# Output stores of the feed-forward passes on two DMA queues instead of one

## What was changed

Of a group's four output stores the first two (partitions 0 to 63) stay on the queue of the loads. The last two (partitions 64 to 127) are issued by ScalarE at the end of `mixed(n)`, after it has waited for its own four evictions of the group. Both halves still signal the same semaphore of the output slot, so what waits for the slot is as before. It holds for all 32 groups of both passes.

```diff
             def store_rows(n):
                 sp.wait_ge(s["o_out"], EIGHT + (n + 1) * Q)
                 out = dst[n * Q * P:(n + 1) * Q * P, :].rearrange("(q r p) c -> q p r c", q=Q, r=Q)
-                for q in range(Q):
+                for q in range(Q // 2):
                     sp.dma_start(out[q], out_rows(n)[q * TPR:(q + 1) * TPR, :, :]).then_inc(stored[out_slot(n)], 16)
...
                     A.activation(out_rows(n)[:, r, :], banks_of(n)[r][:, :], ACT.Identity,
                                  bias=ms_off[:, r, n:n + 1]).then_inc(s["o_out"], 1)
+                act.wait_ge(s["o_out"], EIGHT + (n + 1) * Q)
+                out = dst[n * Q * P:(n + 1) * Q * P, :].rearrange("(q r p) c -> q p r c", q=Q, r=Q)
+                for q in range(Q // 2, Q):
+                    act.dma_start(out[q], out_rows(n)[q * TPR:(q + 1) * TPR, :, :]).then_inc(stored[out_slot(n)], 16)
```

## What the kernel has to compute

```python
def _L0_ffn_ref(x, W_res, W_pre, W_post, H_res_base, H_pre_base, H_post_base, gate, W_branch):
    ...
    x_norm = x * jax.lax.rsqrt(jnp.mean(x * x, axis=-1, keepdims=True) + RMS_EPS)
    H_res_logits = (x_norm @ W_res.T).reshape(B, T, n, n) + H_res_base
    H_pre_logits = x_norm @ W_pre.T + H_pre_base
    H_post_logits = x_norm @ W_post.T + H_post_base
    H_res = sinkhorn_log(H_res_logits)          # 50 iterations
    ...
    H_res = (1.0 - g) * I + g * H_res
    x_streams = x.reshape(B, T, n, C)
    x_pre = jnp.einsum('btnc,btn->btc', x_streams, H_pre)
    y = x_pre @ W_branch
    x_mixed = jnp.einsum('btij,btjc->btic', H_res, x_streams)
    y_distributed = jnp.einsum('btc,btn->btnc', y, H_post)
    return (x_mixed + y_distributed).reshape(B, T, nC)

x = x + 0.5 * _L0_ffn_ref(_layernorm(x, axis=-1), ...)
x = x + _L0_attn_ref(_layernorm(x, axis=-1), ...)
x = x + 0.5 * _L0_ffn_ref(_layernorm(x, axis=-1), ...)
```

## Baseline

| | |
|---|---|
| median of 3 runs | 3871.27 us (3859.86 to 3875.84) |
| the profiled execution, its own time | 3873.82 us |
| its span | 3872.0 us |
| granted TensorE clock, mean | 0.955 |
| PE, DVE, ACT, POOL busy | 91%, 87%, 69%, 69% |
| DMA queues q1, q10: share of 16 engines | 32.7%, 5.7% |

### Its profile

The page is one execution under the profiler, slowest core; times in us unless marked ns, Lnnn a source line. Parts: engine busy times, 40 slices in busy tenths (PEclk is TensorE's granted clock), DMA queues, the critical chain, the costliest instruction groups (busy, mean ns, idle before and its releaser), DMA issues. The chain is left out here.

```text
span 3872.0 us, 100478 instructions
## 1 busy us (share of the span) xinstructions
PE 3520.9 (91%) x33384; PEld 2542.0 (66%) x33384; DVE 3356.5 (87%) x5333; ACT 2675.0 (69%) x5398; POOL 2668.5 (69%) x2449
## 2 busy tenths in 40 slices
PE   7868748899999999999999999999999999888685
PEld 6423134477778878787787778778777777763231
DVE  7789343299999999999999999999999999787890
ACT  5665457567767877777777777777777777567554
POOL 0012200199999999999999999999999999700111
PEclk9989879899999999999999999999999999999897
DMA  9549898622123112212212211311221111295498
GB/s 305 195 147 313 250 330 299 181 64 64 42 47 75 43 42 70 53 40 69 59 40 56 68 47 32 82 53 40 60 64 42 42 37 39 70 318 187 157 296 231
DMA packets 397753, 450.14 MB, mean 116 GB/s; under 512 B 83341, under 2 KB 215053, under 8 KB 396941
## 3 DMA queue, kind: packets, MB, share of 16 engines
q1 hardware_dynamic: 310686, 372.04, 32.7%
q10 hardware_dynamic: 86576, 71.84, 5.7%
HBM read 291.24 MB, written 152.57 MB: 115 GB/s over the span
## 5 line engine op out<-in xcount | busy, mean ns | idle before, releaser
L1687 POOL TENSOR_TENSOR scan_ch<-scan_hs,scan_c_bc 128x512 f32<-128x512 f32 x2048 | 2529.6, 1281 | 194.7 <-DMA scan_c_bc<-projected 120.4
L1648 DVE TENSOR_TENSOR_SCAN scan_hs<-scan_decay,scan_h_last,scan_bx 128x512 f32<-128x512 f32 x2048 | 2439.3, 1258 | 27.4 <-PE scan_bx L1730 25.2
L1511 ACT ACTIVATE scan_decay<-scan_neg_dt,scan_a_pos 128x512 f32<-128x512 f32 x2048 | 1405.7, 711 | 0.2 <-DVE scan_hs L1648 0.2
L1730 PE MATMUL scan_bx<-scan_b_diag,scan_u_time 64*128 64x128 f32 x16384 | 1197.6, 286 | 23.7 <-DVE scan_hs L1648 17.1
L1756 PE MATMUL scan_acc<-spare_spare,scan_ch 128*128 128x128 f32 x8192 | 1190.5, 282 | 13.2 <-POOL scan_ch L1687 9.0
L1730 PEld LDWEIGHTS scan_bx<-scan_b_diag,scan_u_time 64*128 64x128 f32 x16384 | 1001.9, 188 | 288.9 <-DVE scan_hs L1648 156.7
L1756 PEld LDWEIGHTS scan_acc<-spare_spare,scan_ch 128*128 128x128 f32 x8192 | 883.4, 141 | 256.0 <-POOL scan_ch L1687 90.0
L573 POOL TENSOR_TENSOR ffn_pre_blk<-ffn_const,ffn_ms_pre 128x128 f32<-128x128 f32 x64 | 28.0, 439 | 398.3 <-PE ffn_xp L706 260.8
L1481 ACT ACTIVATE scan_ln1p<-scan_work 128x512 f32<-128x512 f32 x128 | 76.7, 599 | 312.1 <-PE scan_work L1707 312.1
L722 PE MATMUL ffn_yp<-ffn_wb,ffn_y_slots 128*128 128x512 f32 x512 | 249.0, 632 | 8.9 <-ACT ffn_y_slots L894 8.9
L580 POOL TENSOR_TENSOR ffn_mix_blk<-ffn_const,ffn_ms 128x32 f32<-128x32 f32 x256 | 56.1, 250 | 224.8 <-PE ffn_op L757 131.4
(11 more groups left out here) (235 smaller groups left out, 3716.2 us busy)
## 6 DMA issues: line engine op xcount, KB each, us to landing
carried_rows<-x_dram SPq DMA_DIRECT2D x32, 1024.0 KB, 6.5
ffn_ring<-x_dram SPq DMA_DIRECT2D x32, 1024.0 KB, 5.9
carried_rows<-x SPq DMA_DIRECT2D x32, 1024.0 KB, 8.9
normed<-project_xT ACTq DMA_DIRECT2D x8, 4096.0 KB, 19.7
spare_spare<-normed SPq DMA_DIRECT2D x128, 256.0 KB, 2.8
scan_x_blk<-x SPq DMA_DIRECT2D x128, 256.0 KB, 2.8
x<-scan_o_sb ACTq DMA_DIRECT2D x128, 256.0 KB, 2.2
ffn_rows<-x SPq DMA_DIRECT2D x32, 1024.0 KB, 6.2
```

The lines of the kernel that those rows point to most:

```text
L1511: A.activation(decay[:, n % RSLOTS, :], neg_dt[:, j % 2, :], ACT.Exp, scale=a_pos[:, j % DT, n:n + 1]).then_inc(s["decay"], 1)
L1648: V.tensor_tensor_scan(hs[:, n % HSLOTS, :], decay[:, n % RSLOTS, :], bx[n // 2 % 2][:, n % 2::2], h_last[:, j % DT, n:n + 1], ALU.mult, A ...
L1687: POOL.tensor_tensor(ch[:, n % GSLOTS, :], hs[:, n % HSLOTS, :], c_bc[:, par, n, :], ALU.mult).then_inc(s["scaled"], 1)
L1730: mm = PE.matmul(bx[p % 2][:, first:first + P], u_time[rows, j % 2, a, :], b_diag[rows, par, p, a, :, :].rearrange("p t e -> p (t e)"), st ...
```

## A guess before measuring

It took the overlapped stages as bound by DMA and VectorE, the last tail by the load queue's issues. Tail gains of 8 and 3 us, 11 less 4 lost, gave 7 us: 3864 us, range 3848 to 3880.

## On the chip

Run time went down by 0.51%.

| | before | after |
|---|---|---|
| median | 3870.81 us (7 runs, 3859.86 to 3875.84) | 3851.22 us (7 runs, 3841.25 to 3861.36) |
| ratio, 95% interval | | 0.9949 [0.9933, 0.9965] |
| span of the profiled execution | 3872.0 us | 3845.8 us |
| DMA queues q1, q10: share of 16 engines | 32.7%, 5.7% | 29.2%, 8.2% |

The change makes the kernel about 20 us, 0.5%, faster. The two profiled executions lie 26 us apart, more than the medians, so the stretches are compared and not the spans.

The account below looks back on a forecast made before the run.

Parts of the forecast that it names:

- The stages that mix while y is made gain nothing and lose 2 us in each pass.: Overlapped stages: DMA busy 0.97, VectorE 62.5 of 65 us, so no gain; ScalarE's added issues lose 2 us per pass.
- The tail is paced by the load queue's issues, and two stores fewer shorten that queue's work.: Last tail: the load queue's issues take about 4.9 us a group; with two stores gone it needs about 3.2.
- The bytes need 4.2 us a group, at the 316 GB/s of the fuller stage; so the pace becomes 4.3.: Last tail: 1.31 MB a group need 4.2 us; a group goes from 4.9 to 4.3, some 8 us over 14 groups.
- The first pass's tail already moves 291 GB/s at a share of 0.93, so it gives 3 us.: First pass's tail: already at 291 GB/s and DMA share 0.93, so a gain of 3 us there.
- ScalarE could become the limit, at 4.1 us a group.: Last tail: ScalarE needs 2.4 us plus about 1.7 for its issues, so 4.1 us a group.
- The way to a slower time, 0.8 us lost in each overlapped group,: Overlapped stages, 32 groups: ScalarE's microsecond issues hold back evictions; about 3886 us; chance of slower by over 0.5%: 0.08.

## Looking back

### Why the prediction was right in direction and too small

The main cause of the 19.6 us (3870.8 to 3851.2 us, ratio 0.9949) is that the stores under way now mix the lower and the upper 64 partitions better, in the two tails where stores and small loads set the pace. With the same two queues and the same issues, but all stores of the last tail reading partitions 0 to 63, that tail took 92.7 us instead of 69.2, at 238 GB/s instead of 327. With one queue, and the four stores of a group (quarters of 32 partitions) merely issued in the order 0, 2, 1, 3, it took 74.8 us instead of 82.8, and the kernel 14 us less. The packets show the same: of those of 2 KB, 29% took 120 ns or more before, 15% with that order, 12% with the change and 65% with all stores from the lower half; the quick ones took about 84 ns. The rest of the gain, 5.6 us of the last tail, comes with the second queue and goes with DMA engines that are busy 0.99 instead of 0.93 of the time.

The prediction said 3864 us, 3848 to 3880, and 0.75 for a change within 0.5%. The time lies inside, 13 us below the likeliest case; the ratio's interval, 0.9933 to 0.9965, spans the 0.5% bound. The direction was right partly by luck: nothing in the prediction says that it matters which partitions the two queues read, and the same two queues with stores of one half alone made the tail longer than before. Point by point:

- *The stages that mix while y is made gain nothing and lose 2 us in each pass.* They gained nothing, as forecast from a DMA share of 0.97 and a busy VectorE. But they lost nothing either: 132.1 us before and 132.0 after in the last pass, 133.2 and 132.9 in the first. With the split in the tails alone the kernel took 3850.5 us, a ratio of 0.9936 that can't be told from that of the whole change. The term was 4 us too dear; ScalarE's waits absorbed its issues wholly.
- *The tail is paced by the load queue's issues, and two stores fewer shorten that queue's work.* This step failed. The chain of waits did run through those issues, for 27.9% of the last tail, and the queue was hardly ever idle; but their length was an effect. With half the bytes in as many issues and pieces, the pace fell from 4.82 to 3.00 us a group. With y's loads taken off the load queue, the remaining issues did not get shorter: 0.9 to 1.2 us each, where they took about 0.9. With the change two issues take up to 3.2 us; with all stores from the lower half two take up to 4.0.
- *The bytes need 4.2 us a group, at the 316 GB/s of the fuller stage; so the pace becomes 4.3.* The pace became 3.90 us. A rate of a stage with another mix was taken as the ceiling; the tail itself moves 327 GB/s. That term was mis-sized: 14 x (4.82 - 3.90) = 13 us, measured 13.6, where 8 was forecast.
- *The first pass's tail already moves 291 GB/s at a share of 0.93, so it gives 3 us.* It gave 9.3 us to its last store issue and about 7 after the next stage. The share of 0.93 was read as nearly full. Slow packets count as busy time: the tail with all stores from one half shows 0.98 at 238 GB/s. The contrast with the last tail was also smaller than it looked. The 0.82 and 240 GB/s that the prediction set beside it are a mean over a stretch with the start and the end of that tail in it; its steady part ran at 0.92 and 269.
- *ScalarE could become the limit, at 4.1 us a group.* It did, at 3.90: its four evictions, 2.43 us, and two issues, 0.9 to 1.8 us, follow each other without a wait and make up 82% of the chain that ended last. The bytes are in it too, as the issues grow with what is under way: the first of the two took 0.32 to 0.38 us, the second up to 1.41, and the DMA share is 0.99.
- *The way to a slower time, 0.8 us lost in each overlapped group,* did not happen: the loss there is zero within 0.3 us a pass.

The errors of the terms (4 us too much loss, 5.6 too little in the last tail, about 4 in the first) add up to the 13 us by which the time was missed.

The Trainium skill, page "SBUF — State Buffer", section "Door 1: The DMA port swizzle", says that partitions 0 to 63 reach only the eight even ports of sixteen, and 64 to 127 the odd ones, and that 32 partitions and 64 reach equally many. By its figure of 436 GB/s for all ports, stores from one half would have 218, 4.8 us for a group's 1.05 MB, and y's load 0.6 more: an estimate of 5.4 us a group. The tail with all stores from the lower half agrees, at (3840.83 - 3779.72) / 11 = 5.56 us.

The Trainium skill, page "DMA: Bandwidth & Descriptors", section "Issuing engines are not separate DMA queues", says that issuing from several engines only saves the time in which the sequencer initiates the transfer. The runs agree in so far as two queues with all stores from one half made the last tail longer, 92.7 us instead of 82.8. They don't show what the 4.5 us of a second queue for y's loads alone are.

What stays open: the step from 74.8 us (one queue, better order) to 69.2 us (two queues) goes with a higher share of busy time and hardly with quicker packets, but no run changed the one without the other. The run with all stores from the lower half also read the same rows twice, and no run tells that apart from reading one half. And moving y's loads alone took the kernel from 3876.3 to 3862.5 us, as much as the better order did, of which its tails in the profiled execution show only 8.0 us.

### What to carry to other kernels

When transfers cover only 32 or 64 partitions, try first to order them so that neighbours lie in different halves of the 128, before any is moved to another queue: here one changed `for` line alone took the kernel from 3875.1 to 3860.9 us. An issue that takes 0.9 us where the same one takes 0.32 elsewhere in the profile is a queue that is held back by its transfers, so ask what they wait for and don't count issues. Read the rate beside the DMA share: 0.92 at 269 GB/s, where other stretches reach 330, is room.

### What the runs showed of the hardware

- A DMA share near 1 says little of the rate: 0.98 with 238 GB/s and 0.99 with 327 GB/s, for the same sizes, queues and issues; only the partitions differed.
- A quick packet of 2 KB took about 84 ns, and with all stores from the lower half most took 140 to 180 ns. Counting those of 120 ns or more, with stores of one half alone 65% were slow, with a group's stores in the order 0, 1, 2, 3 on one queue 29%, in the order 0, 2, 1, 3 15%.
- An issue of 256 KB took 0.32 us at its shortest on both queues. In the last tail with the change it took up to 2.4 us on the load queue and 1.4 us on ScalarE's, depending on what was under way.
- ScalarE paid for that too: its two issues a group held it for 0.9 to 1.8 us, in which it evicted nothing.
